# Rounded phases in PSUM planes, head sums placed between real heads, and a reordered tail in a macaron attention kernel

**Trace summary.** The page is one execution under the profiler, slowest core; times in us unless marked ns, Lnnn a source line. Parts: engine busy times, 40 slices in busy tenths (PEclk is TensorE's granted clock), DMA queues, the critical chain, the costliest instruction groups (busy, mean ns, idle before and its releaser), DMA issues.

```text
span 268.5 us, 4338 instructions
## 1 busy us (share of the span) xinstructions
PE 227.3 (85%) x1323; PEld 152.4 (57%) x1323; DVE 204.7 (76%) x563; ACT 124.7 (46%) x190; POOL 126.4 (47%) x141
## 2 busy tenths in 40 slices
PE   4959299999963989999998997995988799999950
PEld 1424299999951543343242333364774399999940
DVE  3959368999987859987999989639428378999950
ACT  2500234444513549989599498312600234545300
POOL 8372877255550002669879393000000677455550
PEclk9988889999996899999999997999556999999985
DMA  6799633110115000000000000000640133211110
GB/s 186 219 355 372 232 106 98 42 43 31 42 39 167 0 2 0 0 0 0 0 2 0 0 0 0 4 0 1 196 119 0 59 99 101 59 42 36 36 39 10
DMA packets 19349, 18.36 MB, mean 68 GB/s; under 512 B 2944, under 2 KB 16512, under 8 KB 19200
## 3 DMA queue, kind: packets, MB, share of 16 engines
q1 hardware_dynamic: 16768, 11.80, 14.2%
q0 software_dynamic: 2560, 6.30, 7.6%
HBM read 11.80 MB, written 6.29 MB: 67 GB/s over the span
## 4 chain that ended last, share of the span: by engine, by line
PE 50%; ACT 17%; DVE 8%; issue 8%; SPq 7%; DMA 7%; POOL 1%; POOLq 0%; ACTq 0%; DVEq 0%
PE p_a L845 9%; PE p_b L845 8%; PE p_y L854 7%; PE p_m L854 7%; PE p_x L962 4%; DMA rows<-pairs,tok_i 3%; ACT cs L660 3%; PE p_b L771 3%; ACT rows L673 3%; PE p_a L803 3%; SPq L358 2%; ACT sq L688 2%; SPq L344 2%; DMA pairs<-xr 2%; ACT xn L668 1%
## 5 line engine op out<-in xcount | busy, mean ns | idle before, releaser
L600 ACT COPY w_now<-w_sb 128x644 f32 x46 | 33.4, 731 | 23.9 <-DVE rows L1217 12.3
L436 POOL DMA_INDIRECT rows<-pairs,tok_i x32 | 33.5, 1048 | 17.1 <-issue 9.1
L771 PE MATMUL p_b<-ones_b 128*128 128x512 bf16 x97 | 30.2, 478 | 10.6 <-DMA xr<-x_rows 6.7
L1208 DVE TENSOR_SCALAR hT<-p_a,w_now 128x128 f32<-128x128 f32 x96 | 27.0, 343 | 13.2 <-PE p_a L845 12.6
L845 PE MATMUL p_a<-imb,w_now 128*128 x192 | 26.9, 284 | 0.1
L854 PE MATMUL p_y<-w_sb,hT 128*128 x192 | 25.7, 277 | 0.8 <-DVE hT L1208 0.8
L771 PEld LDWEIGHTS p_b<-ones_b 128*128 128x128 bf16 x97 | 11.3, 121 | 26.3 <-issue 14.1
L1208 DVE TENSOR_SCALAR hT<-p_b,w_now 128x128 f32<-128x128 f32 x88 | 24.8, 344 | 0.8 <-PE p_b L845 0.2
L845 PEld LDWEIGHTS p_a<-imb,w_now 128*128 128x128 f32 x192 | 24.1, 197 | 1.0 <-issue 0.6
L854 PEld LDWEIGHTS p_y<-w_sb,hT 128*128 128x128 f32 x192 | 23.3, 192 | 1.5 <-issue 1.4
L442 POOL DMA_INDIRECT x_rows<-rows,tok_i x16 | 15.8, 985 | 17.2 <-DVE rows L1225 16.9
(11 more groups left out here) (245 smaller groups left out, 426.2 us busy)
## 6 DMA issues: line engine op xcount, KB each, us to landing
w_sb<-in_w SPq DMA_DIRECT2D x2, 2048.0 KB, 9.3
pairs<-xn SPq DMA_DIRECT2D x8, 256.0 KB, 3.6
pairs<-xr SPq DMA_DIRECT2D x8, 256.0 KB, 3.8
xr<-in_x SPq DMA_DIRECT2D x4, 256.0 KB, 3.7
xr<-x_rows SPq DMA_DIRECT2D x4, 256.0 KB, 3.5
cw_sb<-in_conv_w SPq DMA_DIRECT2D x1, 512.0 KB, 4.0
w_sb<-in_b SPq DMA_DIRECT2D x1, 512.0 KB, 9.5
rows<-pairs,tok_i POOLq DMA_INDIRECT x32, 2.8
```

Source lines behind the costliest of these rows:

```text
L436: g_.indirect_dma_start(out=rows[:, b, :, :].rearrange("p i d -> p (i d)"), out_offset=None, in_=pairs[:, :], in_offset=bass.IndirectOffse ...
L600: nc.scalar.copy(w1_now[:, i % 3, :], w1_sb[:, bass.ds(e, 1), :].rearrange("p a h -> p (a h)")).then_inc(w1_ready, 1)
L771: mm(p_b[:, :], ones_b[:, :], ones, start=True, stop=True)
L1208: last = ts(hT[:, i % 2, P * j:P * (j + 1)], p_h[i % 2][:, P * j:P * (j + 1)], w1_now[:, i % 3, HID + j:HID + j + 1], 0.0, ALU.add, ALU.max)
```

**Starting point.**

- median of three runs: 268.37 us
- the profiled execution: 270.27 us, span 268.5 us
- busy in the span: PE, DVE, ACT, POOL: 85%, 76%, 46%, 47%
- stretch 122 to 139 us: PE, DVE, ACT, POOL busy: 16.91, 15.62, 13.88, 14.52 of 17 us
- stretch 139 to 156 us: PE, DVE, ACT, POOL busy: 16.05, 16.58, 12.79, 12.67 of 17 us
- stretch 156 to 178 us: PE, DVE; granted TensorE clock: 19.55, 15.37 of 22 us; 0.92
- stretch 178 to 190 us: PE, DVE; granted clock: 8.23, 10.58 of 12 us; 0.95
- stretch 190 to 205 us: PE, DVE; granted clock: 12.76, 5.84 of 15 us; 0.50

**Reference program.**

```python
x_val = z[..., :D].reshape(b, l, K, H)              # K = 32 heads of H = 4, M = 4 angles theta
phi = x_val[..., None] * theta
cos_b, sin_b = (jnp.cos(phi), jnp.sin(phi))
poly = w[0] + w[1] * x5 - w[2] * jnp.square(x5)
p_w = (p * time_weight)[..., None]
num_re, num_im, den = cumsum over time of (p_w * poly * cos_b, p_w * poly * sin_b, p_w)
re, im = num_re / max(den, 1e-4), num_im / max(den, 1e-4)
mean_sq = (sum(re ** 2) + sum(im ** 2)) / (2.0 * H * M)      # per head
rs = rsqrt(mean_sq + 1e-05)
y = re * rs * norm_scale[:H * M] @ W_re + im * rs * norm_scale[H * M:] @ W_im
x = x + (y * silu(x_gate)) @ out_proj_w
logits = layernorm(x) @ gate_w.T + gate_b            # start of the last mixture: routing by argmax
```

**Modification.** For chunks 2 and 3 ScalarE writes the rounded phases plane by plane into two PSUM banks (`round_planes`) and VectorE reduces them plane by plane from there (`reduce_planes`). On TensorE the sums of squares of the chunk before stand between the two halves of the real heads, and in the tail the order of heads, spreads, sums and outputs is another. ScalarE takes the real squares before the sine, GpSimd makes the last phases behind the product of the real part, and VectorE places the last inversion and the first residual add before the last gated heads. GpSimd normalises the second group of tokens instead of ScalarE, and warming matmuls are added ahead of the turns. The diff is cut in the waits (`reduced(c)` counts the reduced planes up to chunk `c`).

```diff
...
         dve_step = sem("dve_step")
         pool_step = sem("pool_step")
+        reduced = lambda c: (0, M, M + 2, 2 * M + 2, 3 * M + 2)[c + 1]
         N_SMALL = 10 * 16
 
...
             elif g == NG - 1:
                 engine.wait_ge(xn_ready, 2 * sum(V_TILES) + n + 1)
+            elif g == 1:
+                engine.wait_ge(xnp_ready, n + 1)
             else:
-                engine.wait_ge(xna_ready, 2 * (NT - sum(V_TILES)) + GT * g + n + 1)
+                engine.wait_ge(xna_ready, 2 * (NT - sum(V_TILES)) + GT * (g // 2) + n + 1)
 
         block = ctx.enter_context(nc.Block())
...
 
                 pool.wait_ge(val_ready, c + 1)
-                pool.wait_ge(r_ready, M + 2 * (c - 1))
+                pool.wait_ge(r_ready, reduced(c - 1))
                 for m in range(M):
                     g_.tensor_scalar(ub[:, m, :], val[:, c % 2, :], th_sb[:, m:m + 1], 0.0, ALU.mult, ALU.add).then_inc(ua_ready, 1)
...
                     pool.wait_ge(im_sums, M * c)
                 times_envelope(c, imb[:, :, :], sn[:, :, :]).then_inc(im_ready, 1)
+
+            def normalise_group(g):
+
+                pool.wait_ge(rstd_ready, 3)
+                pool.wait_ge(xt_done, 2 * NG)
+                pool.wait_ge(sin_ready, NG)
+                for n in range(GT * g, GT * (g + 1)):
+                    g_.tensor_scalar(xn[:, n, :], xr[:, n, :], ln[:, 4, n:n + 1], ln[:, 6, n:n + 1],
+                                     ALU.subtract, ALU.mult).then_inc(xnp_ready, 1)
 
             token_blocks(0)
...
             polynomial(2)
             imag(1)
+            real(2)
             phases(3)
-            real(2)
             polynomial(3)
             imag(2)
             real(3)
             imag(3)
+            normalise_group(1)
             token_blocks(1)
             passes(1)
...
 
                 act.wait_ge(val_ready, c + 1)
-                act.wait_ge(r_ready, M + 2 * (c - 1))
+                act.wait_ge(r_ready, reduced(c - 1))
                 act.wait_ge(th_ready, 1)
                 for m in range(M - ACT_M[c], M):
...
 
                 half = cs[:, c % 2, 2 * h:2 * h + 2, :]
-                act.wait_ge(r_ready, 2 * h + 2 if c == 0 else M + 2 * (c - 1) + h + 1)
+                act.wait_ge(r_ready, reduced(c - 1) + (h + 1 if c == 1 else 2 * h + 2))
                 if c >= 2:
                     act.wait_ge(re_sums, M * (c - 1))
...
             def round_phase(c):
                 act.wait_ge(ua_ready, sum(ACT_M[:c + 1]))
-                if c >= 2:
-                    act.wait_ge(sin_ready, c - 1)
                 nc.scalar.activation(vb_of(c)[:, :, :], ub[:, :, :], ACT.Identity, bias=round_c[:, :]).then_inc(v_ready, 1)
 
+            def round_planes(c, planes):
+                act.wait_ge(ua_ready, sum(ACT_M[:c + 1]))
+                for m in planes:
+                    if m < 2:
+                        act.wait_ge(val_ready, NG)
+                        act.wait_ge(r_ready, M + 2 + M * (c - 2))
+                    else:
+                        act.wait_ge(r_ready, M + 2 + M * (c - 2) + m - 1)
+                    nc.scalar.activation(p_val[m % 2][:, :], ub[:, m, :], ACT.Identity, bias=round_c[:, :]).then_inc(v_ready, 1)
+
             def sine(c):
-                act.wait_ge(r_ready, M + 2 * c)
+                act.wait_ge(r_ready, reduced(c))
                 act.wait_ge(im_ready, c)
                 nc.scalar.activation(sn[:, :, :], vb_of(c)[:, :, :], ACT.Sin, scale=-TWO_PI).then_inc(sin_ready, 1)
...
             round_phase(1)
             values(2)
+            real_squares(0)
             cosine(1, 0)
             cosine(1, 1)
             sine(1)
-            real_squares(0)
             den_squares()
-            round_phase(2)
+            values(3)
+            round_planes(2, (0, 1))
             imag_squares(0)
             gates(1)
-            values(3)
+            round_planes(2, (2, 3))
             folded_squares(0)
             cosine(2, 0)
             cosine(2, 1)
+            real_squares(1)
             sine(2)
-            real_squares(1)
-            round_phase(3)
             imag_squares(1)
+            round_planes(3, (0, 1))
             gates(2)
+            round_planes(3, (2, 3))
             folded_squares(1)
             cosine(3, 0)
             cosine(3, 1)
+            real_squares(2)
             sine(3)
-            real_squares(2)
-            imag_squares(2)
             gates(3)
             root_table()
             expand_rs(0)
             expand_rs(1)
+            imag_squares(2)
             folded_squares(2)
             real_squares(3)
...
             group_roots(0, slice(0, 2 * GT))
             normalise_group(0)
-            normalise_group(1)
             to_free(2 * NG)
             to_free(2 * NG + 1)
...
                 pe.wait_ge(rs_ready, c + 1)
                 if c == 0:
-                    pe.wait_ge(val_ready, NG)
+                    pe.wait_ge(r_ready, reduced(NG - 1))
                 if c == 1:
                     pe.wait_ge(g_ready, NG)
...
                 pe.wait_ge(yt_ready, c + 1)
                 if c == 0:
-                    pe.wait_ge(val_ready, NG)
+                    pe.wait_ge(r_ready, reduced(NG - 1))
                 if c == 1:
                     pe.wait_ge(gate_ready, NG)
...
             weights(2)
             imag_heads(0)
-            real_heads(1)
+            real_heads(1, (0, 1))
             real_parts(0)
             imag_parts(0)
+            real_heads(1, (2, 3))
             project_gates(2)
             square_sums(0)
             weights(3)
             imag_heads(1)
-            real_heads(2)
+            real_heads(2, (0, 1))
             real_parts(1)
             imag_parts(1)
+            real_heads(2, (2, 3))
             project_gates(3)
             square_sums(1)
             imag_heads(2)
+            real_heads(3, (0, 1))
+            spread_rs(0)
+            spread_rs(1)
             real_parts(2)
             imag_parts(2)
-            spread_rs(0)
-            spread_rs(1)
-            real_heads(3, (0, 1))
+            real_heads(3, (2, 3))
             square_sums(2)
-            real_heads(3, (2, 3))
+            imag_heads(3, (0, 1))
+            outputs(0)
             real_parts(3)
-            imag_heads(3, (0, 1))
             imag_parts(3)
             imag_heads(3, (2,))
...
             imag_heads(3, (3,))
             spread_rs(2)
-            outputs(0)
             outputs(1)
             spread_rs(3)
             outputs(2)
             outputs(3)
+            pe.wait_ge(x_ready, 2)
+            keep_warm(4)
             turn(2 * NG)
             turn(2 * NG + 1)
...
                     half = vb_of(c)[:, m:m + 2, :]
                     stt(half, half, ROUND, ub[:, m:m + 2, :], ALU.subtract, ALU.subtract).then_inc(r_ready, 1)
+
+            def reduce_planes(c):
+
+                if c == 3:
+                    dve.wait_ge(sin_ready, 2)
+                for m in range(M):
+                    dve.wait_ge(v_ready, 1 + M * (c - 2) + m + 1)
+                    stt(vb_of(c)[:, m, :], p_val[m % 2][:, :], ROUND, ub[:, m, :], ALU.subtract, ALU.subtract).then_inc(r_ready, 1)
 
             def first_reduce(m):
...
             imag_sums(0)
             real_sums(1)
-            reduce_phase(2)
+            reduce_planes(2)
             envelope(2)
             gate_heads(0)
...
             invert_sums(0)
             real_sums(2)
-            reduce_phase(3)
+            reduce_planes(3)
             envelope(3)
             gate_heads(1)
...
             scale_heads(0)
             scale_heads(1)
-            imag_sums(3, (0, 1))
+            imag_sums(3)
             invert_sums(2)
-            imag_sums(3, (2, 3))
+            attend(0)
+            group_stats(0)
+            invert_sums(3)
             gate_heads(3)
             scale_heads(2)
-            invert_sums(3)
-            attend(0)
-            group_stats(0)
             attend(1)
+            scale_heads(3)
             group_stats(1)
-            scale_heads(3)
             attend(2)
             invert_variances(0, 2 * GT)
             shifts(0, 0, 2 * GT)
+            attend(3)
             group_stats(2)
-            attend(3)
             group_stats(3)
             norm_last()
...
```

More of the change, by code:

```diff
@@ L234, in build @@
         xna_ready = sem("xna_ready")
+        xnp_ready = sem("xnp_ready")
         rstd_ready = sem("rstd_ready")
```

**Effect.** New time over old: 0.9713, so faster.

The changed kernel takes 260.96 us in the median (259.16 to 262.54) against 268.38 us for the kernel before: a ratio of 0.9713, with a 95% interval of 0.9675 to 0.975. The profiled execution took 262.29 us, with a span of 260.2 us (268.5 before).

A forecast was written before the change was run, and what follows sets the result against it. TensorE and VectorE were taken to share the limit from about 118 to 200 us. Gains of 2.0, 1.5, 2.0, 0.7 and 1.3 us sum to 7.5, less 1.5 for new waits: 262.4 us, range 258.3 to 266.8.

The forecast's parts named there:

- The reduction in PSUM gives VectorE back 2 us a chunk: Phase reduction of chunks 2 and 3: four planes take about 2.9 us instead of 4.93, returning 2 us to VectorE in each.
- TensorE lets through 2.0 us in both chunks together: Chunks 2 and 3: TensorE passes on only part of VectorE's saving, counted as 2.0 us for both chunks together.
- Real heads placed ahead of the spreads fill TensorE's wait, 1.5 us: Tail: TensorE idles 1.54 us for the spread roots; real heads run there instead, worth 1.5 us.
- VectorE's last inversion, residual add and statistics move into its wait, 2.0 us: Tail: this VectorE work behind the last head moves into its 5.64 us wait before that head, worth 2.0 us.
- GpSimd takes the second normalisation, 0.7 us: Second token group: its four transposes no longer go at ScalarE's pace (1.54 us), worth 0.7 us.
- The three warming matmuls leave the busy stretch, 1.3 us: TensorE: the three warming matmuls no longer stand in the busy stretch, worth 1.3 us.
- Minus 1.5 us for the alternation of ScalarE and VectorE over two banks: 1.5 us taken off the gain for new waits, above all ScalarE and VectorE alternating over two PSUM planes.
- The clock, up to 3.5 us, given a third: Logits: if earlier warming matmuls keep TensorE's clock up, as much as 3.5 us more is gained; chance a third.
- The slower end, by GpSimd's later phases: Last chunk's later phases and the alternation delay chunk 3's cosines beyond the tail's gain, clock falling: about 271 us; slower 0.09.

**Why the prediction was right, and which terms were not.**

The time fell from 268.4 to 261.0 us where 262.4 was forecast, so direction and size held; the single terms did so less well.

The main cause is that the change took away two limits of the chunks at once. In the kernel before a loop over three engines (cosines, sine, real squares, real sums, heads, head sums, copy) took 16.87 us a chunk, and VectorE's own list, with a reduction of the phases that waits for GpSimd, was only 0.42 us shorter. With the PSUM planes alone the kernel took 268.70 us, with the new order of the chunks alone 269.02, both no faster than before. Out of the changed kernel, putting the phases back into SBUF cost 4.9 us (265.86) and putting back the order 3.1 us (264.06). The traces say the same without the rest of the kernel: from the value projection of chunk 3 to the last gated heads the changed kernel takes 52.54 us, 57.99 with the phases back in SBUF, 57.25 with the old order, 57.61 with the planes alone and 56.81 with the new order alone (the kernel before: 59.22, of which 1.6 go with a low clock in its profiled execution). The new order made the second limit longer, too: with the phases in SBUF its reduction took 6.38 us in place of 4.93, and the cosines of two chunks started 17.52 us apart. With both limits gone TensorE's list of 14.90 us a chunk is what is left, and it runs without a gap from 118.96 to 171.50 us. The change to GpSimd's order was not tried by itself.

- **The reduction in PSUM gives VectorE back 2 us a chunk.** Right: 4.93 us became 2.79 in chunk 2 and 4.51 became 2.79 in chunk 3. It was argued that VectorE is slowed while GpSimd runs beside it; with the phases back in SBUF one half took 5.24 us and ended 1.1 us behind GpSimd's product, the other 1.21 us with GpSimd idle, so it is held up rather than slowed. The Trainium skill says in SBUF — State Buffer, Who interferes with whom, that a VectorE instruction with two SBUF inputs contends with a GpSimd instruction that reads SBUF; by the table in its section Summary: rules for kernel authors the later one blocks until the first ends. The trace agrees: the first half, begun 0.44 us behind the product, did not end before it, and the planes with one PSUM input took 0.67 to 0.69 us beside such a product.
- **TensorE lets through 2.0 us in both chunks together.** Mis-sized. The chunks gave 3.03 us, and what they handed on into the tail came on top. The step that failed is taking TensorE's one visible wait and one stretched group of heads, 0.85 us each, for the ceiling. The trace before held 1.04 us of idle time in the two chunks and two such groups (4.55 us where 3.70 are needed), 2.7 us together. A group of heads that waits plane by plane counts as busy: TensorE was busy 35.22 of 36.26 us before, and yet the same list needed 33.23 us.
- **Real heads placed ahead of the spreads fill TensorE's wait, 1.5 us.** Wrong in size: the wait went, but that was worth 0.35 us. With the old tail put back behind the new chunks TensorE idled 0.97 us there, and the last gated heads came only 0.35 us later, since the new tail places 0.98 us of first outputs ahead of them. From the chunk's end to those heads the kernel with the planes alone, also with the old tail, needed 21.38 us and the old tail behind the new chunks 19.66, so about 1.7 us was handed on by engines that arrive earlier. The rest of the 22.96 us of the kernel before, 1.6 us, belongs to its profiled execution: from 165.82 to 169.00 us the mean granted clock was 0.61 there, and four real heads took 3.11 us, against 1.88 us in the kernel with the planes alone at a clock of 1.00.
- **VectorE's last inversion, residual add and statistics move into its wait, 2.0 us.** Right: the stretch behind the last gated heads went from 7.59 to 5.29 us. Putting the old tail back made it 7.60 again, and the time 262.86 us, 1.9 us more.
- **GpSimd takes the second normalisation, 0.7 us.** Wrong in size: 0.19 us. GpSimd needs 3.12 us for its four tiles, as long as ScalarE needed for all eight (3.18). The last of that group's four transposes now waits for GpSimd. This was read from the two traces, and was not undone by itself.
- **The three warming matmuls leave the busy stretch, 1.3 us.** A misreading of the diff, which adds four and leaves the three; they still take 1.29 us on the chain.
- **Minus 1.5 us for the alternation of ScalarE and VectorE over two banks.** Not seen: those waits are 0.22 to 0.60 us and end off TensorE's list, which has no gap.
- **The clock, up to 3.5 us, given a third.** It did not come: the four added matmuls end at 176.19 us, and the granted clock stands at 0.50, the lower level of 1.2 GHz, from 180.51 to 190.38 us, as it did in the kernel before on the same work (190.15 to 200.18 us); ahead of it TensorE waited 1.35 us for the first normalised tile and then went at the pace of the normalisations, at a mean of 0.73.
- **The slower end, by GpSimd's later phases.** It did not come, though narrowly: in the changed kernel the phases of chunk 3 end at 141.60 us and ScalarE begins to round them at 141.62.

The sum came out close because the misses offset each other: the chunks, with what they handed on, gave about 4.7 us (3.03 + 1.7) where 2.0 was counted, and the spreads, the warming matmuls and the normalisation gave 0.35, 0 and 0.19 us where 3.5 had been; the 1.5 us taken off for new waits did not come. That the terms added up to nearly the right time was luck.

**What to carry to other kernels.**

Where each of two parts of a change gains nothing by itself, look for two limits of nearly equal length, and walk the loop that comes back to the same instruction one chunk later: a wait of 0.4 us on one engine is all that tells the second limit from the first. A busy share of 97% on an in-order engine is no floor, since groups that wait piece by piece count as busy; compare the length of the same list where nothing waits. An order that moves the moment at which two engines start can make one of them wait longer for the other, here 6.4 in place of 4.9 us for one reduction, so order and operand placement are to be tried together.

**What the runs showed of the hardware.**

The cost of a VectorE operation with two SBUF inputs (the half of a reduction, 128x1024) beside GpSimd depended on the moment it began: 1.21 us with GpSimd idle, 3.79 us where GpSimd's product had run for 1.9 us, and 5.24 us where it had run for 0.44 us. In the six reductions of chunks 2 and 3 in the kernel before, the changed kernel with the phases back in SBUF, and the new order alone, the first half took 3.38 to 5.24 us and always ended 1.07 to 1.10 us after the product. The cumulative sums, which read one full input from SBUF and name a PSUM bank as the second, took 1.2 us each with GpSimd at work.

The low clock of TensorE falls on different stretches in different executions. Executions of the changed kernel took 262.29, 262.54, 259.63 and 259.16 us at mean granted clocks of 0.915, 0.909, 0.927 and 0.944. In the profiled one the first passes of the last mixture (202.88 to 210.00 us) ran at 0.76, and the stretch from the first turned tile to the end took 1.44 us more than in the profiled execution before, which stood at 1.00 in its first passes. With the old order of the chunks the second group's logits took 1.99 us, and 3.59 us in the changed kernel. So differences of 1 us between two of these profiles, outside the chunks, were not read as effects of the change.
